# First layer of a four-layer graph network: the order of the stages within a group's turn, and a longer unrolled head

### What is the reference?

```python
h = relu(layernorm(x))
for _ in range(3):                               # rounds
    e_in = concat([X[edge_dst], X[edge_src]])    # per edge
    msgs = relu(relu(e_in @ fe_W1 + b1) @ fe_W2 + b2) @ fe_W3 + b3
    m = segment_sum(msgs, edge_dst, n)           # back to the nodes
    X = mlp3(concat([X, m]))
x = x + X
```

### Which lines change?

In the windowed form of the first layer the lists of stages are put in another order on three engines. On TensorE, z is made with a lag of two groups instead of one and stands second in the turn, and the scatter has a lag of four instead of three and stands third, ahead of the gathers. On ScalarE, the parts of z have a lag of two and stand ahead of the copy of the transposition. On VectorE, both one-hots of the group stand ahead of the last group's selection and sum; the low part and the scatter's one-hots have a lag of three instead of two. PRO, the number of groups unrolled at the head of every such loop of every layer, goes from 6 to 10.

```diff
-        PRO = 6
+        PRO = 10
...
                     if windows:
                         window_table(r, tabA, HID)
-                        skewed(eng, [(0, window_turns(r + 1, s_xr, base, 1, 2 * HID)),
+                        skewed(eng, [(0, window_turns(r + 1, s_xr, base, 1, 2 * HID)), (2, middle[1]),
+                                     (4, window_scatters(base, P9, 2 * HID + 1)),
                                      (0, rest_gathers(base, tabB, 4, lambda b: (2 + b,), (0, 1))),
-                                     (0, window_gathers(base, HID, s_xr, base, 1, False, (0, 1))), (1, middle[0]),
-                                     (3, window_scatters(base, P9, 2 * HID + 1)), (1, middle[1])])
+                                     (0, window_gathers(base, HID, s_xr, base, 1, False, (0, 1))), (1, middle[0])])
...
                         window_table(r, 2 * HID)
-                        skewed(eng, [(0, window_copies(base, 2 * HID)), (1, turn),
-                                     (1, z_parts(base, used_by(s_sc, base)))])
+                        skewed(eng, [(0, window_copies(base, 2 * HID)), (2, z_parts(base, used_by(s_sc, base))),
+                                     (1, turn)])
...
                     if windows:
-                        skewed(eng, [(1, rest_select9(base)), (0, src_side), (1, both_sides(base)),
-                                     (0, window_onehots(base)), (1, hidden(base, s_xr)),
+                        skewed(eng, [(0, src_side), (0, window_onehots(base)), (1, rest_select9(base)),
+                                     (1, both_sides(base)), (1, hidden(base, s_xr)),
                                      (4, window_sum(base, 2 * HID + 1)),
-                                     (2, low9(base)), (2, onehot_m(base, rel, WIN))])
+                                     (3, low9(base)), (3, onehot_m(base, rel, WIN))])
```

### Where does the old version spend its time?

One profiled execution on the slowest core, in us unless ns is written; L12 is line 12 of the kernel. 1 busy time (PEld: TensorE's weight loads), 2 busy tenths in 40 slices (PEclk: granted clock), 3 DMA queues, 4 the chain that ended last, 5 costly groups with the idle time before them and its releaser, 6 DMA issues. The chain is left out here.

```text
span 3589.5 us, 93193 instructions
## 1 busy us (share of the span) xinstructions
PE 2767.9 (77%) x25135; PEld 2147.9 (60%) x25136; DVE 2918.9 (81%) x9632; ACT 674.7 (19%) x2563; POOL 1986.6 (55%) x2353
## 2 busy tenths in 40 slices
PE   0588887678888688888577777759999999788887
PEld 0477776567767567666455555546666666455556
DVE  3677777477777477777699999979999998999995
ACT  0111111111111111111111111112222222111111
POOL 2477776477777377777377777725555555000000
PEclk9966666576665566666699999969999999899997
DMA  6333332244333233333111111101111111122110
GB/s 74 61 87 89 90 90 72 54 90 90 86 90 76 49 86 90 90 89 82 20 28 29 28 29 28 33 25 41 41 41 41 41 41 29 53 57 57 58 56 15
DMA packets 239457, 208.79 MB, mean 58 GB/s; under 512 B 108844, under 2 KB 174124, under 8 KB 239404
## 3 DMA queue, kind: packets, MB, share of 16 engines
q1 hardware_dynamic: 178260, 199.17, 20.2%
q0 software_dynamic: 48352, 8.49, 4.9%
q10 hardware_dynamic: 12792, 0.55, 0.4%
HBM read 206.66 MB, written 1.38 MB: 58 GB/s over the span
## 5 line engine op out<-in xcount | busy, mean ns | idle before, releaser
L532 POOL DMA_INDIRECT g<-table_b,rows x1071 | 1058.3, 988 | 298.3 <-issue 287.7
L768 PE MATMUL bank<-ohm,ohY 128*112 128x456 f16 x3264 | 670.7, 358 | 86.0 <-DVE ohY L1398 83.1
L678 PE MATMUL bank<-tabB,ohY 128*128 128x126 f16 x4896 | 520.1, 282 | 133.0 <-DVE ohY L1294 131.8
L768 PEld LDWEIGHTS bank<-ohm,ohY 128*112 128x112 f16 x3264 | 415.1, 130 | 297.2 <-DVE ohY L1398 85.8
L1410 DVE TENSOR_SCALAR ohm<-iota_m,m7d 128x128 f16<-128x128 f16 x3264 | 581.6, 268 | 0.1
L678 PEld LDWEIGHTS bank<-tabB,ohY 128*128 128x128 f16 x4896 | 461.9, 128 | 160.3 <-DVE g L1320 119.4
L510 POOL TENSOR_TENSOR ohY<-parts,q7d 128x896 f16<-128x896 f16 x204 | 344.6, 1710 | 359.3 <-DVE parts L1388 359.3
L532 POOL DMA_INDIRECT gx<-table_h,rows x408 | 414.3, 1016 | 113.1 <-issue 111.8
L1410 DVE TENSOR_SCALAR ohm<-iota_m,m4s 128x456 f16<-128x456 f16 x1632 | 425.0, 340 | 13.8 <-PE bank L768 13.8
L828 PE MATMUL bank<-bd_y,tT 128*128 128x288 f32 (+1 forms) x1224 | 392.9, 460 | 13.0 <-ACT tT L993 12.2
L719 PE MATMUL bank<-ohm,parts 128*19 128x128 f16 (+1 forms) x3264 | 344.7, 270 | 7.2 <-DVE ohm L1410 7.1
(11 more groups left out here) (241 smaller groups left out, 2968.2 us busy)
## 6 DMA issues: line engine op xcount, KB each, us to landing
bcX<-rel_dst SPq DMA_DIRECT2D x510, 256.0 KB
bcY<-lo_src SPq DMA_DIRECT2D x255, 114.0 KB
bcY<-lo_src SPq DMA_DIRECT2D x153, 142.5 KB
g<-table_b,rows POOLq DMA_INDIRECT x1071
gx<-table_h,rows POOLq DMA_INDIRECT x408
bcY<-hi_src SPq DMA_DIRECT2D x255, 14.0 KB
bcY<-hi_src SPq DMA_DIRECT2D x153, 17.5 KB
work<-in SPq DMA_DIRECT2D x2, 400.0 KB
```

Of the source, the lines that this page charges most:

```text
L532: eng.indirect_dma_start(dst[b][:, t, :], None, tab[:, :], bass.IndirectOffsetOnAxis(at[:, b, t:t + 1], 0)) \
L678: mm = eng.matmul(bank[k][:, t * HI * f:(t + 1) * HI * f], oh[1][b][:, c, at * 128:(at + 1) * 128], view[:, p, c, :, :], start=(c == 0 and ...
L768: mm = eng.matmul(acc[p][0:Q7 * F, 0:SPAN7], spread7[b][:, t, p, :, :].rearrange("p q f -> p (q f)"), ohm[b][:, t, 0:SPAN7], start=first a ...
```

### How fast was the old version?

| | before |
|---|---|
| median of 3 runs | 3599.16 us (3597.3 to 3599.75) |
| the profiled execution's own time | 3591.2 us |
| its span | 3589.5 us |
| mean granted TensorE clock | 0.808 |
| busy: PE, DVE, POOL, ACT | 2767.9, 2918.9, 1986.6, 674.7 us |
| granted clock, 180 to 600 us (rounds) | 0.65 |
| granted clock, 1150 to 1600 us (rounds) | 0.64 |
| PE, DVE, POOL busy, 1150 to 1600 us | 350.97, 320.16, 313.16 of 450 us |

### Faster or slower?

The edit cost 0.76% of the run time.

| | before | after |
|---|---|---|
| median, 5 runs each | 3599.16 us (3596.08 to 3604.75) | 3626.21 us (3621.13 to 3633.24) |
| ratio of after to before, 95% interval | | 1.0076 (1.006 to 1.0092) |
| profiled execution: own time, span | 3591.2, 3589.5 us | 3626.21, 3624.5 us |
| gathers of table_b on GpSimd, busy | 1058.3 us | 1090.2 us |
| such gathers of 1.50 us or more, of 1071 | 6 | 57 |

The account below looks back on a forecast made before the run. The prediction took GpSimd's issue of indirect gathers to bound the first layer's three rounds, with VectorE and TensorE in slack. It summed 3599 - 8 (GpSimd's waits) + 5 (longer drain) to about 3596 us, range 3570 to 3622 us.

Parts of the forecast that it names:

- GpSimd sets the end in the rounds: First layer's three rounds: GpSimd's seven gathers per pair of groups (1058.3 us) set the end; VectorE, TensorE follow with slack.
- TensorE trades its wait for ohY for one on the copy of the transposition: First layer, TensorE: ohY wait, about 47 us a round, mostly goes; exposed copy costs some 40 us a round.
- Moving ohX ahead of the sum: First layer, VectorE's order: spends 0.5 us of VectorE's 1 us of slack a group.
- GpSimd's few waits for VectorE: First layer, GpSimd waiting on VectorE's sum: 3.7 us in 67 groups could go, at most 17 us in 306.
- The drain of a round: End of first-layer rounds: scatter's one-hots lag three groups instead of two, 4 to 5 us longer in three rounds.
- The longer unrolled head: Head of every loop, ten groups unrolled instead of six: put at nothing.
- The way to the other side: First layer: TensorE a second limit at low clock, exposed 0.4 us of half of 306 groups paid: +61 us, 3660 us.

### Why was the prediction wrong?

The main cause: the change put VectorE's fp16 one-hots of a group, the two of ohY (the source side) and that of ohX (the destination side), back to back, a run of 1.07 to 1.15 us in which GpSimd often cannot finish the indirect gathers that pace the first layer. 57 gathers of the 1071 took 1.50 us or more instead of 6, all gathers together 1090.2 us instead of 1058.3, and the kernel 3626.21 us instead of 3599.16. With VectorE's selection alone moved in between the two, everything else of the change in place, the gathers took 1060.3 us and the kernel 3598.66 us. With these one-hots ahead as the only change to the old kernel, they took 1123.8 us and the kernel 3653.99 us.

The prediction was 3596 us with a range of 3570 to 3622; point by point:

- GpSimd sets the end in the rounds, TensorE and VectorE follow with slack: right. In the variants that were run, the time followed the gathers' busy time, but for differences of a few us. TensorE's waits did not set it: with the selection moved in between the one-hots, its waits for ohY, the copy, the scatter's one-hots and the hidden layer were 247.5 us together beside 147.7 before the change, and the kernel took 3598.66 us beside 3602.66.
- TensorE trades its wait for ohY for one on the copy of the transposition, of about 0.4 us a group, and the two nearly cancel: right in kind. The first went from 132.0 to under 1 us, the second is 73.3 us in the three rounds, 0.24 us for each of 306 groups, less than was estimated. Two waits that it did not name came besides: for the scatter's one-hots (7.1 to 70.2 us) and for the hidden layer (6.4 to 138.0 us).
- Moving ohX ahead of the sum spends 0.5 us of VectorE's slack, and nothing more. This is the step that failed. It counted ohX as time on VectorE alone. The gathers' duration, a mean of 988 ns with a floor of 940 in the trace before, was taken as fixed, and the order of VectorE's instructions changes it. It rose to 1018 ns, 31.9 us in all beside a span 35.0 us longer, and carried nearly the whole loss.
- GpSimd's few waits for VectorE could go, up to 17 us, of which 8 were counted: wrong. They rose from 10.7 to 15.6 us; the total idle before the gathers fell by 3.3 us.
- The drain of a round is 4 to 5 us longer in three rounds: right in kind, too small. GpSimd's waits for the next table, which span the drain and the dense part behind it, grew by 7.8 us in all (132.5 to 137.2 and 44.5 to 47.6 us).
- The longer unrolled head is worth nothing: right. Alone it measured 3599.43 us beside 3602.66, ratio 0.9995 (0.9984 to 1.0006).
- The way to the other side, TensorE as a second limit at the low clock that pays the exposed copy, +61 us, did not come about: with all of the change but the two one-hots ahead, 77.6 us of waiting for the copy included, the kernel took 3591.08 us, a ratio to before of 0.9964 (0.9951 to 0.9977). The loss came from another side, which the prediction did not name.

What would have warned of it in the trace before: GpSimd as the pacing engine, its durations spread (940 to 2377 ns for one and the same instruction), and VectorE in fp16 one-source instructions beside it. The Trainium skill, SBUF — State Buffer, Who interferes with whom, names `tensor_scalar`, which the one-hots are, as one that can take the ports that GpSimd needs. That a port is what is held is an inference: the runs show which instructions hold a gather, when it is let go, and that a 173 ns reduction inside the run brings the long gathers from 57 to 11 and the kernel to 3609.13 us.

### What carries over to other kernels?

Where GpSimd issues indirect DMAs on the path, the durations of its instructions depend on what VectorE does beside them: place VectorE's long one-source fp16 instructions apart, with an fp32 reduction between them, as the selection and the 173 ns pause both are, and read the spread of the gathers' durations, not only their waits. Before two stages are made neighbours in a list, ask what the old order put between them. Taking a wait from an engine with slack need not be worth anything. With VectorE's two one-hots left where they were, the rest of this change took 12 us off, but 10 us of that lie in shorter gathers, and TensorE still waited 142.7 us for ohY and the copy, beside 132.0 us for ohY before.

### What did the runs show of the hardware?

- A gather can be held over several instructions of VectorE, not only for one: beside three fp16 one-hots in a row (ohY, ohY, ohX, 1.07 to 1.15 us) it took up to 1.66 us instead of 0.94 and ended 0.12 us after the last of them, or up to 1.93 us and ended 0.81 to 0.87 us after it. A 173 ns fp32 reduction in the run brought the long ones from 57 to 11.
- Most gathers that meet such a run are not held for long: in the changed kernel 392 of the 1071 overlapped one of 1 us or more, and 54 of these were over 0.5 us longer than usual.
- The eight short one-hots for the scatter (128x128 fp16, 1.46 us in a row) hold gathers little by themselves: in the second layer before the change, the 39 gathers that lie wholly within them took 0.953 us. With ohY right behind them it is otherwise: 24 gathers there that overlap the scatter's one-hots, ohY and the additions behind it took 1.556 us on average.
- A long instruction of another kind holds none: 40 gathers wholly inside fp32 reductions of 1.24 us took 0.948 us.
- An fp16 one-hot of 1024 elements, written and read with elements 512 apart in turn, took 2785 ns instead of some 480, and held gathers for its whole length: a gather of 4.05 us ended 0.14 us after it.
